# The differences of the decays ahead of the product with the state, in a fused Mamba and MLP block

**Profiler page.** How to read it: one execution, slowest core, us unless ns; L and a number is a source line. 1 busy time by engine, 2 the same in 40 slices (tenths; PEclk the granted TensorE clock), 3 DMA queues, 4 the chain that set the end, 5 groups by cost and what they waited for, 6 DMA issues and landing times.

```text
span 893.0 us, 10502 instructions
## 1 busy us (share of the span) xinstructions
PE 813.0 (91%) x3618; PEld 651.1 (73%) x3618; DVE 503.3 (56%) x832; ACT 348.3 (39%) x554; POOL 404.5 (45%) x492
## 2 busy tenths in 40 slices
PE   1784999979989899999999999999999999999945
PEld 0563877758768688787788888888888888888834
DVE  5564875785599545434457555537555537333274
ACT  4255547455535656323432323333333323233200
POOL 6125534462443654233436544347544448344233
PEclk9996999989999999999999999999999999999968
DMA  7101000201202241291341434232433242300101
GB/s 272 48 0 47 24 25 25 71 24 48 72 25 95 106 141 36 101 336 48 119 153 42 171 118 142 83 133 83 160 117 111 83 165 102 112 12 12 56 15 48
DMA packets 35029, 79.89 MB, mean 89 GB/s; under 512 B 4257, under 2 KB 4257, under 8 KB 34977
## 3 DMA queue, kind: packets, MB, share of 16 engines
q1 hardware_dynamic: 34976, 79.21, 25.5%
HBM read 70.81 MB, written 8.39 MB: 89 GB/s over the span
## 4 chain that ended last, share of the span: by engine, by line
PE 65%; DVE 4%; POOL 1%; issue 1%; ACT 1%; POOLq 0%; ACTq 0%; DVEq 0%
PE p_in L585 35%; PE p_d L604 4%; PE p_s L604 4%; PE p_st L604 4%; PE p_y L604 4%; PE p_o L563 4%; PE p_o L537 2%; PE p_in L449 2%; PE p_y L499 1%; DVE bn L1392 1%; PE p_o L646 1%; PE p_tr L553 1%; PE p_tr L545 1%; DVE front L1397 1%; PE p_y L526 0%
## 5 line engine op out<-in xcount | busy, mean ns | idle before, releaser
L585 PE MATMUL p_in<-turned_hi,wide 128*128 128x512 f32 x896 | 294.3, 399 | 0.0
L1101 POOL TENSOR_TENSOR wide<-front,wide 128x512 fp32r<-128x512 f32 x112 | 159.7, 1446 | 211.4 <-ACT wide L824 211.4
L585 PEld LDWEIGHTS p_in<-turned_hi,wide 128*128 128x128 f32 x896 | 168.9, 189 | 39.7 <-issue 0.5
L585 PE MATMUL p_in<-turned_lo,wide 128*128 128x512 f32 x448 | 177.0, 395 | 0.0
L1379 DVE TENSOR_TENSOR p_in<-p_in,g 128x512 f32<-128x512 f32 x56 | 39.0, 697 | 140.9 <-PE p_in L585 140.9
L449 PE MATMUL p_in<-turned_hi,wide 128*128 128x512 f32 x320 | 110.5, 411 | 8.3 <-DVE front L1247 7.5
L585 PEld LDWEIGHTS p_in<-turned_lo,wide 128*128 128x128 f32 x448 | 84.6, 189 | 19.3 <-issue 0.5
L449 PEld LDWEIGHTS p_in<-turned_hi,wide 128*128 128x128 f32 x320 | 62.8, 196 | 26.5 <-DVE front L1247 10.7
L840 ACT CAST wide<-p_in 128x512 fp32r<-128x512 f32 x45 | 26.4, 587 | 137.2 <-DVE p_in L1379 130.0
L835 ACT ACTIVATE g<-p_in 128x512 f32<-128x512 f32 x56 | 33.5, 599 | 113.9 <-PE p_in L585 113.8
L449 PE MATMUL p_in<-turned_lo,wide 128*128 128x512 f32 x160 | 65.0, 406 | 0.0
(11 more groups left out here) (249 smaller groups left out, 1589.3 us busy)
## 6 DMA issues: line engine op xcount, KB each, us to landing
front<-gate_up SPq DMA_DIRECT2D x56, 512.0 KB, 4.0
zs<-down SPq DMA_DIRECT2D x28, 256.0 KB, 4.6
xin<-down SPq DMA_DIRECT2D x28, 256.0 KB, 5.4
xin<-x SPq DMA_DIRECT2D x8, 512.0 KB, 4.0
xr<-x SPq DMA_DIRECT2D x16, 256.0 KB, 2.7
h_scratch<-xr SPq DMA_DIRECT2D x16, 256.0 KB, 2.0
front<-h_scratch SPq DMA_DIRECT2D x4, 1024.0 KB, 5.7
xr<-x SPq DMA_DIRECT2D x8, 512.0 KB, 4.5
```

What stands on the lines that cost most here:

```text
L585: ins = nc.tensor.matmul(out[:, :], l[:, k, which, :], zts(r, j, k * BT, BT), start=(c == 0), stop=(c == 3 * KD - 1))
L1101: ins = nc.gpsimd.tensor_tensor(gu_lo[n % RING][:, part], gu_raw[n % GU_RAW][:, part], gu_hi[n % RING][:, part].bitcast(F32), ALU.subtract)
```

**Starting point.**

| | us |
|---|---|
| median of three runs (lowest to highest) | 897.57 (894.21 to 901.44) |
| profiled execution, its own time | 894.85 |
| its span | 893.0 |
| PE busy, over the span | 813.0 (91%) |
| DVE, POOL, ACT busy | 503.3, 404.5, 348.3 |
| PE busy from 130 to 197 us, in the scan | 60.14 of 67.00 |
| PE busy from 420 to 860 us, in the MLP | 434.26 of 440.00 |

**Task.**

```
cs   = cumsum(dt * A)                        # within the chunk
Ldec = where(tri, exp(cs[q] - cs[k]), 0)     # the differences of the decays
att  = (C @ B^T) * Ldec
Yd   = att @ (X * dt)
states = einsum(exp(cs[-1] - cs), B, X * dt) # new part of the state
S    = exp(cs[-1]) * S + states              # from chunk to chunk
Yo   = (C @ S_before) * exp(cs)              # the product with the state
Y    = Yd + Yo + D * X
```

**Patch.** In TensorE's program of a slot, `between` is put ahead of `from_state`. Nothing else is changed: the waits of both stay with them, and the other engines keep their order.

```diff
                 scores(i, q)
                 if q == 0:
                     turn(j, 1)
+                between(i, q)
                 from_state(i, q)
-                between(i, q)
                 if q == 0:
                     turn(j, 2)
                     turn(j, 3)
```

**After the run.** The edit cost 1.0% of the run time.

The changed kernel takes 903.81 us in the median of 18 runs (901.97 to 905.26), and the kernel before takes 893.84 us beside it (891.30 to 901.44, 18 runs). The ratio is 1.0105, with a 95% interval of 1.0088 to 1.0122: the change costs about 1%, or 10 us. The profiled span is 902.1 us against 893.0 us.

A forecast was written before the change was run, and what follows sets the result against it. TensorE's order of work was taken to set the scan's pace, with its losses kept to the end. Slot losses of 1.0 + 0.7 + 0.9 = 2.6 us a block, about 10 us for four, led to 907 us, range 899 to 915.

The forecast's parts named there:

- the sum: Losses of a block's slots from bare exps: 1.0 + 0.7 + 0.9 = 2.6 us, about 10 us for four blocks.
- The first slots: Slot 0 of each block: the exp leaves 1.5 us bare; 1.0 taken, since transposes behind it have some slack.
- The second slots: Slot 1 of each block: the exp ends 0.6 us after the product's start; 0.7 us charged with signalling.
- the term that was mis-sized: Slot 2 of each block: 0.8 us bare, 0.9 with signalling, because the differences can't fill the 3.65 us gap.
- the longest wait: Slot 2, product's 3.65 us wait for the bank of y: the exp ends even later, so differences can't fill it.
- That VectorE gains nothing from earlier differences: VectorE in the scan: no gain, since its program scales the product with the state first, which now comes later.
- The other side named: Scan: later product only eats existing waits in slots 0 and 2, VectorE's chain shortens; 896 us, no separate chance given.

**Why the prediction was right in its time, and wrong in where the time goes.**

The main cause lies in the third slots of blocks 0 to 2 (a slot is one tile of 128 tokens, a block four of them). There the change makes TensorE stand idle in one piece for 3.2 to 4.4 us, because the differences (`between`) wait for an exp that ScalarE reaches late. Behind the wait TensorE's clock falls from 1.00 to 0.50, and some us of matmuls run at half speed. With that exp moved forward in ScalarE's program, the changed kernel took 896.19 us, a ratio of 1.0010 to the kernel before, where the change alone has 1.0105.

The clock is about half of what these slots lost, by the traces of the two kernels. They grew by 8.9 us: 4.3 us are a later start within the slot, and 4.6 us slower work behind it. With twelve useless matmuls in each of the three waits, and nothing else altered, the changed kernel went from 903.81 to 894.28 us, beside 893.8 and 894.3 us for the kernel before. The wait ends at the same place in the slot as without them; the work behind the three waits took 45.5 us in place of 54.7. This gives back 9.2 us, more than the 4.6 us that the change had added, since the kernel before also ran slow behind its waits (50.2 us). So the filling shows what the clock costs here, and not that the whole loss is clock.

*The forecast.* 907 us was forecast from the 897.57 us known then, a loss of 9.4 us; measured are 903.81 against 893.84 us, a loss of 10.0 us. It named the right thing to wait for: the differences overwrite a bank that ScalarE's exp still reads, the product had hidden that exp, and now they wait for it, 17.5 us over ten waits in the trace after. That part of the mechanism was right.

*What failed is the sum.* It charged each of the first three slots of a block with the time that its exp leaves bare, 1.0 + 0.7 + 0.9 = 2.6 us a block and as much in the last block, and put nothing for the clock. By the traces the first slots lost 1.9 us over four blocks in place of 4.0, the second slots gained 3.1 us, and the third lost 8.9 us, all of it in the first three blocks. The last block lost nothing up to its last slot (49.90 us against 50.42), where the second and third slots have no evacuation in front of the exp. That the total came out near is due to errors that cancel, and so to luck. Between second and third slots the split is not firm: when the exp was moved forward in the kernel before, its time stayed the same (a ratio of 0.9994), but its second slots took 2.8 us less and its third slots 3.0 us more. Together the two kinds lost 5.8 us, not far from the 6.4 us that the sum gives them over four blocks, but in three blocks, and in part through slow matmuls.

*The first slots: bare time that was partly owed anyway.* The wait of 1.55 us is there as forecast. Ahead of that exp ScalarE loads a table, 1.28 us. The Trainium skill (ScalarE activation tables: per-element evaluation and per-set limits, "What a function is on this engine") gives 1283 ns for the load between functions of different sets; the trace agrees. But before the change TensorE waited behind the product there, 0.91 and 0.25 us, for transposed blocks, and most of that wait went into the new one. How much is left hangs on the clock: behind a wait of 1.55 us the slot grew by 1.39 us in block 1, at a clock of 0.91, and by 0.23 us in block 2, at 1.00.

*The second slots: VectorE sets the pace.* In block 2 VectorE's chain starts from a load of the next block, and its steps lie at the same distance from each other in both traces; TensorE waited for it before and after. So a bare exp of 0.46 us costs nothing there. Before, in blocks 1 and 2 a wait of 1.68 us stood in this slot, and in block 2 slow matmuls followed it. In block 0, where TensorE had no wait in this slot, it grew by 0.72 us, as forecast.

*The third slots: the term that was mis-sized.* 0.9 us a slot was taken and 3.0 us measured (8.9 over three). The forecast read the longest wait correctly: the exp ends after the bank of y is free, so the differences can't use the gap. It then priced the rest at full speed, although the row it rested on showed the product at 2.38 us behind a 3.65 us wait, and 1.45 us elsewhere. Part of the 4.3 us of later start is not a loss: TensorE came early, having gained 3.1 us in the second slots, and only waited for the same chain.

*The rivals.* That VectorE gains nothing from earlier differences held: with its order turned to suit, the changed kernel took 902.21 us, so the loss did not lie there. The other side named, 896 us because the later product only eats waits, was wrong for this kernel. It comes close to what happens without the long wait: 896.19 us with the exp of the third slots moved ahead of the split of y, a ratio of 1.0010 (0.9989 to 1.0031). The same move made on the kernel before gave 0.9994, so it has no worth of its own.

*What stays open.* The swap made in the third slots alone cost 0.59%, and in the others alone 0.43%, so the third slots are the larger part and not all. In the trace of the latter kernel the loss is in the first slots, 3.9 us, at a clock of 0.91 in blocks 1 and 2 where it had been 1.00; how much of it is clock and how much bare exp was not isolated by a run. The first slots also kept a loss of 2.0 us in the trace of the changed kernel with the exp of the third slots moved forward; a rest of up to 0.3% lies within the interval of its ratio. The wait of the kernel before was not filled: its three third slots took 50.15 us behind the wait against 45.5 at full clock, which may be worth 4 to 5 us, an estimate from one trace of each, the filled one the fastest of ten.

**What to carry to other kernels.**

Before moving work from behind a matmul group to ahead of it, look up what it waits for in the other engine's program order, not only how long that instruction takes: here an exp of 0.6 us came 3.4 us after its input, because it stood behind work for another slot. And price a wait on TensorE with what follows it: behind three waits of 11.0 us in sum, slow matmuls cost 9.2 us more than with the waits filled. Filling the waits with useless work, or breaking them up by moving the exp, each brought the kernel back to the time of the kernel before. The repair that keeps the order is to move the exp forward, and the cheapest test of whether it is the clock is to fill the wait.

**What the runs showed of the hardware.**

That 36 added matmuls, about 8.7 us of work, make a kernel of 904 us faster by 9.5 us was not expected in this size; 2 to 6 us had been put down. Before the change a wait of 1.68 us (after one of 0.21 us in the same slot) was already followed by matmuls at the lower clock, and after the change a wait of 1.55 us in a first slot was followed by slow ones in block 1 (the slot's clock was 0.91) and by none in block 2 (1.00). The same wait thus cost differently from block to block. Nor does the clock always fall at once: with the swap in the third slots alone, a wait of 3.19 us in block 1 was followed by the product at its full speed (1.45 us), and the granted clock went to 0.50 only about 2 us after the wait had ended.
